# Rows fetched through a transposing DMA, and expert outputs scattered with addition onto residual sums in DRAM

### Which function is being tuned?

```python
x = x + birwkv(layernorm(x), ctx, ctx, w, u)
xf = layernorm(x)
ys = geglu(xf @ Ws1 + bs1) @ Ws2 + bs2              # shared, hidden 256
top_val, top_idx = top_k((xf @ Wr + br) / 1.5, 2)
w  = one_hot(top_idx) weighted by softmax(top_val)  # two experts of a token
yE = geglu(xf @ We1[e] + be1[e]) @ We2[e] + be2[e]  # expert e, hidden 384
x  = x + ys + sum_e w[e] * yE[e]
```

### What was edited?

The tile's row halves are fetched by a transposing DMA straight into the operand layout `txT`, now with 15 slots; a second small DMA fetches the two words of meta data. TensorE's four transposes and ScalarE's copy of each tile are gone. Of each finished group the residual sum `acc` is stored to a DRAM tensor `sums` while the first part runs (the last ones at its end). The scatters add to these rows in DRAM. Two tiles of different experts may hold the same token, so GpSimd loads for each tile two thresholds from a table (`tileW`) and waits by them for the two scatters before it; those of the same expert need no wait. The output buffers are 3 instead of 5. The third part is gone: one DMA copies `sums` to the output. The padding tiles at the end each have rows of their own.

```diff
-    W, R = 15, 5
+    W, R, Y = 15, 5, 3
     PADROW = E * CAP
-    NOWHERE = 1 << 20
+    PADS = 12
+    COPIES = 256
...
-    sorted_d = nc.dram_tensor("sorted_rows", (E * CAP + S, ROW), F32, kind="Internal").ap()
+    sorted_d = nc.dram_tensor("sorted_rows", (E * CAP + PADS * S, ROW), F32, kind="Internal").ap()
     parts_d = nc.dram_tensor("bias_parts", (3, (E + 1) * C), BF16, kind="Internal").ap()
-    y_d = nc.dram_tensor("expert_out", (2 * N, P), F32, kind="Internal").ap()
-    yg_d = y_d.rearrange("(g p j k) c -> g p (j k c)", j=J, p=P, k=2)
+    y_d = nc.dram_tensor("sums", (N + Y * S, P), F32, kind="Internal").ap()
+    yg_d = y_d[0:N, :].rearrange("(g j p) c -> g p j c", j=J, p=P)
+    out_d = out.rearrange("b t c -> (b t) c")
...
-        tin = ctw[:, 0:W * 2 * ROW].rearrange("p (s h r) -> p s h r", s=W, h=2)
-        txT = hidw[:, 0:R * S].bitcast(F16).rearrange("p (s l n) -> p s l n", s=R, l=2)
+        txT = ctw[:, 0:W * S].bitcast(F16).rearrange("p (s l n) -> p s l n", s=W, l=2)
+        tmeta = ctw[:, W * S:W * S + W * 4].rearrange("p (s h r) -> p s h r", s=W, h=2)
         tgl = xn[:, :, :].rearrange("p j c -> p (j c)")[:, 0:KR * S].rearrange("p (k n) -> p k n", k=KR)
-        tyo = dens[:, :, :].rearrange("p s n -> p (s n)")[:, 0:R * S].rearrange("p (s h c) -> p s h c", s=R, h=2)
+        tyo = dens[:, :, :].rearrange("p s n -> p (s n)")[:, 0:Y * S].rearrange("p (s h c) -> p s h c", s=Y, h=2)
...
+        tileW = xT[0:1, 0, 0, 0, 0:4 * NT].bitcast(I32).rearrange("p (r d k) -> p r d k", r=NT // W, d=2)
...
-                sp.dma_start(sorted_d[PADROW:PADROW + S, :].rearrange("(h p) r -> p h r", p=P),
-                             pad[:, :, :]).then_inc(pad_out, 16)
+                sp.dma_start(sorted_d[PADROW:PADROW + PADS * S, 0:P].rearrange("(q p) r -> p q r", p=P),
+                             pad[:, 0:1, 0:P].to_broadcast([P, 2 * PADS, P])).then_inc(pad_out, 16)
+                sp.dma_start(sorted_d[PADROW:PADROW + PADS * S, P:ROW].rearrange("(q p) r -> p q r", p=P),
+                             pmeta).then_inc(pad_out, 16)
...
+                def whole(g):
+                    sp.wait_ge(acc_done, 2 * g + 2)
+                    sp.dma_start(yg_d[g, :, :, :], acc[:, g * J:(g + 1) * J, :]).then_inc(first_out, 16)
...
+                    if g > HALF:
+                        for n in ffns(g - 1):
+                            whole(n)
...
+                for g in ffns(NG):
+                    whole(g)
+                sp.wait_ge(pad_out, 32)
                 sp.wait_ge(padded, 16 * E)
...
+                    link(nc.vector.tensor_tensor(row(5), row(5), row(1), ALU.mult))
+                    link(nc.vector.tensor_reduce(col(7), row(5), AX.X, ALU.max))
+                    link(nc.vector.tensor_tensor(col(7), col(7), tileno[:, :], ALU.subtract))
+                    link(nc.vector.tensor_scalar(col(6), col(7), 0.0, None, ALU.is_ge))
+                    link(nc.vector.tensor_scalar(col(7), col(7), -1.0, None, ALU.is_ge))
...
-                        sp.wait_ge(t_out[c], 32 * i)
-                    sp.dma_start(tin[:, c, :, :], sorted_d[bass.ds(row[c], S), :].rearrange("(h p) r -> p h r", p=P)
-                                 ).then_inc(t_in[c], 16)
-                tiles(sp, mybir.EngineType.SP, tileR, 0, PADROW, body)
+                        sp.wait_ge(t_out[c % Y], FIRST + 32 * (W // Y * (i - 1) + c // Y + 1))
+                    sp.dma_start_transpose(txT[:, c, :, :], sorted_d[bass.ds(row[c], S), 0:C].bitcast(F16)
+                                           ).then_inc(tx_in[c], 16)
+                    sp.dma_start(tmeta[:, c, :, :], sorted_d[bass.ds(row[c], S), P:ROW].rearrange(
+                        "(h p) r -> p h r", p=P)).then_inc(tm_in[c], 16)
+                tiles(sp, mybir.EngineType.SP, tileR, 0, PADROW + (PADS - 1) * S, body)
+                for k in range(Y):
+                    sp.wait_ge(t_out[k], FIRST + 32 * (NT // Y))
+                sp.dma_start(out_d.rearrange("(a r) c -> a (r c)", a=COPIES),
+                             y_d[0:N, :].rearrange("(a r) c -> a (r c)", a=COPIES)).then_inc(out_done, 16)
+                sp.wait_ge(out_done, 16)
...
-                def turnx(i, c):
-                    t = W * i + c
-                    pe.wait_ge(t_in[c % W], 16 * (i + c // W + 1))
-                    if not (isinstance(i, int) and t == 0):
-                        pe.wait_ge(tx_done, t)
-                    for l in range(2):
-                        for h in range(2):
-                            ins = nc.tensor.transpose(p_tx[:, 0, l * S + h * P:l * S + (h + 1) * P],
-                                                      tin[:, c % W, h, l * (C // 2):(l + 1) * (C // 2)].bitcast(F16),
-                                                      identh[:, :])
-                    ins.then_inc(txp_done, 1)
...
-                        pe.wait_ge(tx_done, t + 1)
+                        pe.wait_ge(tx_in[c], 16 * (i + 1))
                     if not (first and c == 0):
                         pe.wait_ge(thid_done, KR * (t - 1) + k + 1)
-                    xh, xl = txT[:, c % R, 0, :], txT[:, c % R, 1, :]
+                    xh, xl = txT[:, c, 0, :], txT[:, c, 1, :]
...
-                def outx(i, c, first):
-                    t = W * i + c
-                    act.wait_ge(txp_done, t + 1)
-                    if not (first and c < R):
-                        act.wait_ge(ta_done, KR * (t - R) + KR)
-                    nc.scalar.activation(txT[:, c % R, :, :], p_tx[:, 0, 0:2 * S].rearrange("p (l n) -> p l n", l=2),
-                                         ACT.Copy).then_inc(tx_done, 1)
...
-                    if not (isinstance(i, int) and t < R):
-                        dve.wait_ge(t_out[(c - R) % W], 32 * (i + (c - R) // W + 1))
-                    nc.vector.tensor_tensor(tyo[:, c % R, :, :], p_ty[:, 0:2 * P].rearrange("p (h c) -> p h c", h=2),
-                                            tin[:, c % W, :, P:P + 1].to_broadcast([P, 2, C]), ALU.mult).then_inc(ty_done, 1)
+                    dve.wait_ge(tm_in[c % W], 16 * (i + c // W + 1))
+                    if not (isinstance(i, int) and t < Y):
+                        dve.wait_ge(t_out[c % Y], FIRST + 32 * (W // Y * i + c // Y))
+                    nc.vector.tensor_tensor(tyo[:, c % Y, :, :], p_ty[:, 0:2 * P].rearrange("p (h c) -> p h c", h=2),
+                                            tmeta[:, c % W, :, 0:1].to_broadcast([P, 2, C]), ALU.mult).then_inc(ty_done, 1)
...
+                def least(i, d, c):
+                    at = tileW[0:1, i, d, c:c + 1] if isinstance(i, int) else \
+                        tileW[0:1, bass.ds(i, 1), d, c:c + 1].rearrange("p r k -> p (r k)")
+                    return pool.value_load(at, min_val=FIRST, max_val=FIRST + 32 * (NT // Y))
+                def body(i, c):
+                    ago = range(min(2, c) if isinstance(i, int) else 2)
+                    behind = [least(i, d, c) for d in ago]
                     pool.wait_ge(ty_done, W * i + c + 1)
                     alone(pool)
+                    for d in ago:
+                        pool.wait_ge(t_out[(c - 1 - d) % Y], behind[d])
+                        alone(pool)
                     for h in range(2):
                         pool.indirect_dma_start(
-                            out=y_d, out_offset=bass.IndirectOffsetOnAxis(ap=tin[:, c, h, P + 1:P + 2].bitcast(U32), axis=0),
-                            in_=tyo[:, c % R, h, :], in_offset=None, bounds_check=2 * N - 1, oob_is_err=False
-                        ).then_inc(t_out[c], 16)
+                            out=y_d, out_offset=bass.IndirectOffsetOnAxis(ap=tmeta[:, c, h, 1:2].bitcast(U32), axis=0),
+                            in_=tyo[:, c % Y, h, :], in_offset=None, bounds_check=N + Y * S - 1, oob_is_err=True,
+                            compute_op=ALU.add).then_inc(t_out[c % Y], 16)
+                pool.wait_ge(first_out, 16 * NG)
+                for k in range(Y):
+                    pool.wait_ge(t_out[k], FIRST)
                 for c in range(W):
-                    body(0, c, True, False)
+                    body(0, c)
                 with pool.Fori(1, NT // W) as i:
                     for c in range(W):
-                        body(i, c, False, False)
-                for c in range(W):
-                    pool.wait_ge(t_out[c], 32 * (NT // W))
-        with nc.Block() as block:
-            @block.sync
-            def _(sp):
-                for g in range(NG):
-                    sp.dma_start(ybuf[:, g, :], yg_d[g, :, :]).then_inc(y_in[g], 16)
-                for g in range(NG):
-                    sp.wait_ge(sum_done, g + 1)
-                    sp.dma_start(og_d[g, :, :, :], acc[:, g * J:(g + 1) * J, :]).then_inc(out_done, 16)
-                sp.wait_ge(out_done, 16 * NG)
-            @block.vector
-            def _(dve):
-                for g in range(NG):
-                    at = acc[:, g * J:(g + 1) * J, :]
```

(91 more changed lines are left out.)

### What did one profiled run look like?

One profiled execution on the slowest core, in us unless ns is written; L12 is line 12 of the kernel. 1 busy time (PEld: TensorE's weight loads), 2 busy tenths in 40 slices (PEclk: granted clock), 3 DMA queues, 4 the chain that ended last, 5 costly groups with the idle time before them and its releaser, 6 DMA issues. The chain is left out here.

```text
span 616.8 us, 16885 instructions
## 1 busy us (share of the span) xinstructions
PE 449.9 (73%) x5114; PEld 371.6 (60%) x5115; DVE 423.8 (69%) x1106; ACT 356.7 (58%) x647; POOL 335.2 (54%) x322
## 2 busy tenths in 40 slices
PE   5688416565545878886599999999998999998000
PEld 2277315464323545563489899978877988997000
DVE  3679985577867576745378778877766777876092
ACT  3473556645166675633278777867766777785000
POOL 4522303777774677770046766666764766666100
PEclk9898757657679899997699999999999999999555
DMA  8940310222121454429333323222221222110299
GB/s 221 255 105 2 88 34 19 89 83 87 49 86 48 143 163 133 134 70 188 81 83 80 82 70 83 78 73 77 68 78 52 73 80 65 55 42 14 90 426 300
DMA packets 74907, 62.39 MB, mean 101 GB/s; under 512 B 7635, under 2 KB 68017, under 8 KB 73808
## 3 DMA queue, kind: packets, MB, share of 16 engines
q1 hardware_dynamic: 65936, 44.51, 26.5%
q0 software_dynamic: 8896, 16.94, 8.5%
HBM read 34.37 MB, written 24.28 MB: 95 GB/s over the span
## 5 line engine op out<-in xcount | busy, mean ns | idle before, releaser
L1464 POOL DMA_INDIRECT expert_out<-dens,ct x150 | 175.0, 1167 | 120.2 <-issue 75.5
L469 POOL DMA_INDIRECT sorted_rows<-rows,slot x128 | 129.5, 1012 | 69.5 <-issue 47.5
L1445 DVE SCALAR_TENSOR_TENSOR ex<-p_ga,vup,xn 128x256 f32<-128x256 f32 x150 | 72.0, 480 | 35.5 <-ACT xn L1405 23.7
L1351 PE MATMUL p_cy<-region,rows 128*128 x450 | 87.2, 221 | 0.0
L1350 PE MATMUL p_cy<-region,rows 128*128 x450 | 85.7, 220 | 2.0 <-DVE dens L1424 2.0
L1352 PE MATMUL p_cy<-region,rows 128*128 x450 | 86.6, 219 | 0.0
L1434 DVE SCALAR_TENSOR_TENSOR rows<-ex,rows 128x768 f16<-128x768 f32 x75 | 71.8, 957 | 13.0 <-ACT rows L1391 11.0
L1381 ACT ACTIVATE hid<-p_xT 128x512 f16<-128x512 f16 x75 | 44.8, 597 | 45.9 <-PE p_xT L1317 45.9
L1405 ACT ACTIVATE xn<-p_nd,vcol 128x256 f32<-128x256 f32 x150 | 69.8, 465 | 2.5 <-PE p_nd L1335 2.5
L1391 ACT ACTIVATE rows<-ex 128x768 f16<-128x768 f32 x75 | 63.2, 843 | 4.4 <-DVE ex L1445 1.8
L1123 PE MATMUL p_xT<-identh,rows 128*128 128x128 f16 x128 | 14.5, 283 | 53.7 <-DVE rows L819 48.9
(11 more groups left out here) (242 smaller groups left out, 1254.4 us busy)
## 6 DMA issues: line engine op xcount, KB each, us to landing
ct<-sorted_rows SPq DMA_DIRECT2D x75, 130.0 KB, 2.3
region<-expert_out SPq DMA_DIRECT2D x8, 1024.0 KB, 11.9
wst<-in_L_ffn_We_dram SPq DMA_DIRECT2D x12, 384.0 KB, 4.3
ct<-in_ctx_dram SPq DMA_DIRECT2D x8, 512.0 KB, 5.8
acc<-in_x_dram SPq DMA_DIRECT2D x8, 512.0 KB, 7.4
rows<-rows SPq DMA_DIRECT2D x8, 512.0 KB, 3.8
out_dram<-acc SPq DMA_DIRECT2D x8, 512.0 KB, 6.1
expert_out<-dens,ct POOLq DMA_INDIRECT x150
```

Of the source, the lines that this page charges most:

```text
L469: pool.indirect_dma_start(out=sorted_d, out_offset=bass.IndirectOffsetOnAxis(ap=slot[:, k, j, m:m + 1], axis=0), in_=rows[:, k, j, m, :], ...
L1351: nc.tensor.matmul(to, hh, wl, start=False, stop=False)
L1445: nc.vector.scalar_tensor_tensor(thid[:, c % R, k, :], p_ta[k][:, 0:S], vup[:, bass.ds(e * (2 * KR) + k, 1)], tgl[:, k, :], ALU.add, ALU.m ...
L1464: pool.indirect_dma_start(out=y_d, out_offset=bass.IndirectOffsetOnAxis(ap=tin[:, c, h, P + 1:P + 2].bitcast(U32), axis=0), in_=tyo[:, c % ...
```

### How fast was the old version?

| what | us |
|---|---|
| measured, median of 3 | 618.19 (615.72 to 619.23) |
| the profiled execution, its own time | 618.51 |
| its span | 616.8 |
| TensorE busy | 449.9 (73%) |
| VectorE busy | 423.8 (69%) |
| ScalarE busy | 356.7 (58%) |
| GpSimd busy | 335.2 (54%) |
| tiles' loads start | 299.46 |
| first and last scatter issue start | 315.27 and 572.94 |

### Did it help?

New time over old: 1.060, so slower.

The changed kernel takes 654.54 us (median of 4 runs, 652.99 to 657.76) and the kernel before 617.92 (median of 4 runs, 615.72 to 619.23). The ratio is 1.060, with an interval from 1.055 to 1.066. The forecast was 600 us.

A forecast was written before the change was run, and what follows sets the result against it. The prediction took TensorE to set the pace of the tile stage, with GpSimd close behind. From 618 us it took 3 for the stage and 20 for the tail and added 5, giving 600 us, range 582 to 655.

The forecast's parts named there:

- In the tile stage TensorE sets the pace, and GpSimd has some 0.7 us of slack in a tile of 3.31 us: Tile stage: TensorE, busy 59.3 of 60 us, sets 3.31 us a tile; GpSimd needs 2.6 us with other engines quiet.
- Adding scatters may be longer to issue, but the stage gains 3 us: Tile stage: only 3 us gained; table loads and waits take 0.4 to 0.6 us of GpSimd's slack; longer issues possible.
- Eleven changes of expert each wait for a landing, mostly absorbed by the buffers: Tile stage: at eleven changes of expert a wait for a scatter to land, mostly hidden by the buffers.
- Four transposes fewer give 0.2 us a tile, 15 us in all, if GpSimd can follow: Tile stage, TensorE: removing four pipelined transposes saves about 0.2 us a tile, 15 us over 75 tiles, if GpSimd follows.
- The tail saves 20 us: Tail: one 4.2 MB copy, taken as 19 us, plus 3 us for the last landing, replaces read-back and write; saves 20 us.
- About 5 us more ahead of the tiles: Added cost of about 5 us: longer table chain, last stores of sums ahead of the first tile's load, wider pads.
- It ends slower if the adding scatter needs more than the 3.3 us of a tile: at 4.0 us a tile, 655: Tile stage: a slow adding scatter or transposing DMA; at 4.0 us a tile, 52 us more, 655 us; slower: chance 0.31.

### Why was the prediction wrong?

The forecast was 600 us and a gain; the kernel went from 617.9 to 654.5 us. **The main cause is that an indirect scatter with addition takes GpSimd 1.55 us to issue, where the same scatter without addition takes 0.98.** With the addition alone taken out of the changed kernel it took 584.56 us, so addition costs 70 us. The steps of the prediction, each in a few words:

- *In the tile stage TensorE sets the pace, and GpSimd has some 0.7 us of slack in a tile of 3.31 us.* TensorE did set the pace of the kernel before, busy 59.33 of 60 us. The slack counts GpSimd's issues at their shortest, 2 x (0.98 + 0.30) = 2.6 us a tile; over the whole stage they took 1.17 us on average (175.0 us for 150), which makes 2.9 us and leaves 0.4. With addition they take at least 2 x (1.55 + 0.30) = 3.7 us, which is over the 3.31, so GpSimd became the pace and the stage grew from 258.65 to 320.3 us.
- *Adding scatters may be longer to issue, but the stage gains 3 us.* This is the step that failed. The doubt was named and then put into the sum at nothing, while an estimated 0.4 to 0.6 us of GpSimd's slack, for which no row was named, went to the table loads and waits. The loads showed no cost: the gap between issues stayed at 0.30 us with and without them. In place of a gain of 3 us the stage lost 61.7. The Trainium skill, in "DMA: Bandwidth & Descriptors", section "SWDGE vs HWDGE vs iDMA", says that for DMAs issued from GpSimd a core of it computes the descriptors in software. The traces fit that in direction, with 32 packets and 0.98 us for a plain scatter of 128 rows and 144 packets and 1.55 us for an adding one. That the added packets are what makes the issue longer is not shown.
- *Eleven changes of expert each wait for a landing, mostly absorbed by the buffers.* This holds only while GpSimd has slack. With plain scatters and the waits kept, the stage lasted 251.6 us, and with plain scatters and no waits (the transposing DMA put alone into the kernel before) 252.2: the waits were absorbed. With adding scatters nothing absorbs them, since the waiting engine is the one that sets the pace: with addition kept, but separate rows and no waits, the kernel took 631.4 us, 23 us less. So the waits make the loss larger, but without them the kernel is still 13.5 us slower than before, while without addition it is 33 us faster. More buffers don't help; with 5 instead of 3 it took 658.6 us. The same page of the Trainium skill, in "Rules for kernel authors", asks for the earlier DMA's semaphore before another accumulate touches the same bytes. Here that wait has a price of twelve gaps of 2.6 to 3.35 us in which GpSimd issues nothing.
- *Four transposes fewer give 0.2 us a tile, 15 us in all, if GpSimd can follow.* The direction was right, the size was double. The transposing DMA alone gave 7.5 us (610.2 for 617.7), and its stage was 6.5 us shorter. With addition GpSimd can't follow, and it gave nothing: 654.2 us without it and 654.5 with it.
- *The tail saves 20 us.* It saved 25.8: from the last scatter's end to the end of the span 42.9 us became 17.1. The copy of 4.2 MB landed after 15.0 us, nearer the 12 us that count the bytes once than the 19 that were taken.
- *About 5 us more ahead of the tiles.* The first scatter started 1.5 us earlier than before (313.79 for 315.27). It started 2 us later than with the transposing DMA alone (311.74), but with the added work kept and the transposes back on TensorE it started at 314.60, 0.7 us before the old kernel. So the added work cost 2 us or nothing, not 5.
- *It ends slower if the adding scatter needs more than the 3.3 us of a tile: at 4.0 us a tile, 655.* That is the case that came about, with 320.3 / 75 = 4.27 us a tile on average: 3.70 of issues and gaps, 0.40 of long gaps, 0.16 of lengthened issues. That 654.5 lies so near 655 is luck. The stage grew by 61.7 us and not by 52, and the tail and the part ahead of the tiles came out some 12 us better than was counted, 5.8 and 6.5. Slower by over 0.5% had a chance of 0.31, for this case and for a slow transposing DMA together, and the profile had the reason to raise it: an engine at most 0.7 us a tile from becoming the pace was given a new kind of work whose price no row showed.

### What carries over to other kernels?

Before work on an engine off the critical path is made longer, divide its slack by the number of operations. Here 0.7 us for two scatters left 0.35 us for each at best, and addition asked for 0.57. A scatter with addition into DRAM saves the read-back, but its price is paid on GpSimd for every issue, and on top of it come landings to wait for wherever two scatters can touch the same row. When an engine shows long waits for a buffer, look first at the pace of the engine that empties it, before adding buffers: 77 us of such waits became 72.8 with five buffers for three, and the stage no shorter.

### What did the runs show of the hardware that was not expected?

- Addition changes how an indirect DMA goes out: 144 packets for 128 rows of 512 bytes instead of 32, and 1.55 us to issue instead of 0.98. The queue's share of the DMA engines doubled with the same 18.76 MB, 10.7% of a span of 582 us to 21.3% of 651 us.
- GpSimd's loads of a threshold from SBUF (147 of them, 0.28 to 0.50 us each in its sequencer) did not show between the scatters, whose gaps stayed at 0.30 us. They ran under the issue before: one began at 426.7 us, while a scatter was being issued from 425.52 to 427.57.
- A transposing DMA of 256 rows of 256 fp16 values took SyncE's queue 1.2 us to issue in most cases (2.5 at most) and landed after 2.5 to 4.3 us. With fifteen slots TensorE waited for one only once, 6.9 us ahead of the first tile; before the change it waited 6.57 us there for the plain load.
- Some issues were longer than their usual time, up to 2.31 us with addition, together 11.9 us of the stage, and up to 1.73 us before the change, together 28 us (175.0 less 150 x 0.98). What stretches them was not tried and stays open.
